# Laying x out in memory by blocks, eight copies of each row, for a three-layer interaction network

## Chip, cores and metric

The kernel runs on one core of a Trainium2 chip. The metric is the device time of one execution in microseconds, as the median of three runs.

## What is computed

The reference is a compressed interaction network: each layer multiplies every field of x with every field of the previous layer's output and contracts the products with a weight. x is 2048 x 39 x 16 in fp32; three layers of 128 outputs; half of the first two layers' outputs feed the next layer.

```python
for i, (W, b) in enumerate(zip(Ws, bs)):
    Wr = W.reshape(F0, Fk, L)                      # F0 = 39, Fk = 39, 64, 64; L = 128
    z = jnp.einsum('bfd,bgd->bfgd', x, h)          # h = x at first
    cur = jax.nn.relu(jnp.einsum('bfgd,fgl->bld', z, Wr) + b[None, :, None])
    if i != n - 1:
        h, direct = cur[:, :L // 2], cur[:, L // 2:]
    else:
        direct = cur
    outs.append(direct)
return jnp.concatenate(outs, axis=1).sum(-1)       # sum over d
```

## The kernel before

The columns (batch times d, 32,768 of them) are worked in 64 blocks of 512. For each block VectorE multiplies rows of x, spread over the partitions, with h in tiles of 128 (or 117) products by 512 columns; ScalarE rounds most products to a high part, GpSimd or VectorE subtracts it for a low part, and TensorE contracts high and low parts (some tiles whole, in fp32) with the weights in PSUM. The blocks are pipelined: period v runs the second layer of block v, the rest of the third layer of block v-1, the first layer of block v+1 and most of the third layer of block v. `x_bc` (two buffers, five groups of four tiles) holds the even rows of x in each of the partitions 0 to 63 and the odd rows in 64 to 127; `x_g` and `x_f` (one buffer each) are the first layer's operands, `x_g` being x rotated by 0 to 19 rows, read from a doubled copy `x2` in memory. The queue of SyncE issues all loads in order, each after the products that free its buffer; the weights are staged in the second `x_bc` buffer and split there, so the second block's x is loaded after all three splits.

Of the kernel before, what the change touches and what calls it, by code (L numbers as in the profile page):

```python
# [6 lines left out]
F = 39  # L7
D = 16
B = 2048
L = 128  # L10
H = L // 2
NCOL = 512
BB = NCOL // D
NBLK = B // BB
KS = 3
P0 = KS * F
T0 = 7
K0_LAST = (20 - KS * (T0 - 1)) * F
T1 = (F + 1) // 2
# [17 lines left out]
NA = 3  # L37
X2_ROWS = 59
X2_CUTS = [0, 2 * NCOL, 4 * NCOL, NBLK * NCOL]

# [130 lines left out]
def build(nc, x_t, w0a_d, w0b_d, w1_d, w2_d, eye_d, b0_d, b1_d, b2_d, y_d):  # L171
# [6 lines left out]
    with ExitStack() as ctx:  # L178
# [3 lines left out]
        def sem(name):  # L182
            return ctx.enter_context(nc.semaphore(name))


        x2 = nc.dram_tensor("x2", (X2_ROWS, B * D), fp32, kind="Internal").ap()

# [6 lines left out]

        x_bc = sb("x_bc", [128, 2, T1, NCOL])
        x_f = sb("x_f", [P0, NCOL])
        x_g = sb("x_g", [P0, T0, NCOL])
# [8 lines left out]
        stage = x_bc[:, 1, :, :].rearrange("p t n -> p (t n)")  # L206
        at_b, at_1 = T0 * L, 2 * T0 * L
        at_2 = at_1 + len(SPLIT_TILES[1]) * L
        stage0 = stage[0:P0, 0:at_b].rearrange("p (t l) -> p t l", l=L)
        stage0_b = stage[0:P0, at_b:at_1].rearrange("p (t l) -> p t l", l=L)  # L210
        stage12 = {1: stage[:, at_1:at_2].rearrange("p (t l) -> p t l", l=L),
                   2: stage[:, at_2:at_2 + len(SPLIT_TILES[2]) * L].rearrange("p (t l) -> p t l", l=L)}

# [4 lines left out]
        z_psum = ctx.enter_context(nc.psum_tensor("z_psum", [128, 2, NCOL], fp32))  # L218

        w0_loaded, w1_loaded, w2_loaded = sem("w0_loaded"), sem("w1_loaded"), sem("w2_loaded")  # L220
        w_f_loaded, bias_loaded = sem("w_f_loaded"), sem("bias_loaded")
        w0_summed, w_high, w_low = sem("w0_summed"), sem("w_high"), sem("w_low")
        x2_made = [sem(f"x2_made{i}") for i in range(len(X2_CUTS) - 1)]
        x_loaded = [[sem(f"x_loaded{g}_{i}") for i in range(2)] for g in range(NGROUP)]
# [18 lines left out]
        def k_rows(s, t):  # L243
            return 128 if s.layer else K0_LAST if t == T0 - 1 else P0


        def load_x(sp, b, par, g):
            for half in range(2):
                rows = x_t[2 * GROUP * g + half:min(2 * GROUP * (g + 1), F):2, bass.ds(b * NCOL, NCOL)]
                n = rows.shape[0]  # L250
                sp.dma_start(x_bc[64 * half:64 * half + 64, par, GROUP * g:GROUP * g + n, :],  # L251
                             rows.unsqueeze(0).to_broadcast([64, n, NCOL])).then_inc(x_loaded[g][par], 16)
                if n < GROUP:
                    sp.dma_start(x_bc[64 * half:64 * half + 64, par, T1 - 1:T1, :],
                                 x_t[F - 1:F, bass.ds(b * NCOL, NCOL)].unsqueeze(0).to_broadcast([64, 1, NCOL])
                                 ).then_inc(x_loaded[g][par], 16)

        def x_count(g, half):
            return (48 if g == NGROUP - 1 else 32) * (half + 1)

        def load_x_pairs(sp, b):
            for j in range(KS):
                sp.dma_start(x_f[j * F:(j + 1) * F, :], x_t[:, bass.ds(b * NCOL, NCOL)]).then_inc(x_f_loaded, 16)
            for j in range(KS):
                cols = x2[j:j + F, bass.ds(b * NCOL, NCOL)]
                src = bass.AP(tensor=cols.tensor, offset=cols.offset, ap=[cols.ap[0], [KS * B * D, T0], [1, NCOL]])
                sp.dma_start(x_g[j * F:(j + 1) * F, :, :], src).then_inc(x_g_loaded, 16)

        def make_x2(eng, n):
            lo, hi = X2_CUTS[n], X2_CUTS[n + 1]  # L270
            eng.dma_start(x2[0:F, lo:hi], x_t[:, lo:hi]).then_inc(x2_made[n], 16)
            eng.dma_start(x2[F:X2_ROWS, lo:hi], x_t[0:X2_ROWS - F, lo:hi]).then_inc(x2_made[n], 16)

        def sp_period(sp, p):
            first, last = p.known and p.v == 0, p.known and p.v == NBLK - 1
            if first:
                sp.wait_ge(x2_made[1], 32)
            if not (p.known and p.v < 2):
                sp.wait_ge(x2_made[2], 32)
            if first:  # L280
                sp.wait_ge(z_made, upto(p, last_of(p, 0, 0)))
                load_x_pairs(sp, 1)
            elif not last:
                for g in range(NA, NGROUP):
                    done = max(n for n, s in enumerate(p.slots) if s.ahead == -1 and s.tiles[-1] < GROUP * (g + 1))
                    sp.wait_ge(z_made, upto(p, done))
                    load_x(sp, p.v + 1, 1 - p.par, g)
            if not p.known or p.v + 2 < NBLK:
                sp.wait_ge(z_made, upto(p, last_of(p, 0, 1)))
                load_x_pairs(sp, p.v + 2)  # L290
                for g in range(NA):
                    done = max(n for n, s in enumerate(p.slots) if s.layer == 2 and s.ahead == 0 and s.tiles[-1] < GROUP * (g + 1))
                    sp.wait_ge(z_made, upto(p, done))
                    load_x(sp, p.v + 2, p.par, g)
# [6 lines left out]
        def _(sp):  # L301
            sp.wait_ge(x2_made[0], 32)
            load_x_pairs(sp, 0)
            for n, (lo, hi) in enumerate(runs(WHOLE_TILES[1])):
                at = WHOLE_TILES[1].index(lo)
                sp.dma_start(w_f[1][:, at:at + hi - lo, :], w1_d[:, lo:hi, :]).then_inc(w_f_loaded, 16)
            for lo, hi in runs(SPLIT_TILES[1]):
                at = SPLIT_TILES[1].index(lo)
                sp.dma_start(stage12[1][:, at:at + hi - lo, :], w1_d[:, lo:hi, :]).then_inc(w1_loaded, 16)
            for g in range(NGROUP):  # L310
                load_x(sp, 0, 0, g)
            for lo, hi in runs(SPLIT_TILES[2]):
                at = SPLIT_TILES[2].index(lo)
                sp.dma_start(stage12[2][:, at:at + hi - lo, :], w2_d[:, lo:hi, :]).then_inc(w2_loaded, 16)
            for n, (lo, hi) in enumerate(runs(WHOLE_TILES[2])):
                at = WHOLE_TILES[2].index(lo)
                sp.dma_start(w_f[2][:, at:at + hi - lo, :], w2_d[:, lo:hi, :]).then_inc(w_f_loaded, 16)
            sp.wait_ge(w_low, 3)
            for g in range(NGROUP):
                load_x(sp, 1, 1, g)  # L320
            for v in range(2):
                sp_period(sp, Period(v, 0, v))
            with sp.Fori(1, NBLK // 2 - 1) as i:
                for par in range(2):
                    sp_period(sp, Period(2 * i + par, i, par))
            for v in (NBLK - 2, NBLK - 1):
                sp_period(sp, Period(v, v // 2, v % 2))
# [53 lines left out]
        def pe_period(pe, p):  # L381
            late = None
            for pos, s in enumerate(p.slots):
                if p.known and p.v == 0:
# [3 lines left out]
                    if s.layer == 1 and s.tiles[0] == 0:  # L388
                        pe.wait_ge(w_high, 2)
                        pe.wait_ge(w_low, 2)  # L390
                        pe.wait_ge(w_f_loaded, 16 * (len(runs(WHOLE_TILES[1])) + len(runs(WHOLE_TILES[2]))))
                    if s.layer == 2 and s.tiles[0] == 0:
                        pe.wait_ge(w_high, 3)
                        pe.wait_ge(w_low, 3)
                m = pe_high(pe, p, pos)
                if s.kind == "F":
# [38 lines left out]
        def act_copy_x_f(act, b):  # L435
            act.wait_ge(x_f_loaded, 48 * (b + 1))
            nc.scalar.activation(x_f_psum[0:P0, :], x_f[:, :], ACT.Copy).then_inc(x_f_copied, 1)  # L437
# [68 lines left out]
        def _(act):  # L506
            make_x2(act, 0)
            act.dma_start(stage0, w0a_d).then_inc(w0_loaded, 16)
            act.dma_start(stage0_b, w0b_d).then_inc(w0_loaded, 16)
            for n, b_d in enumerate((b0_d, b1_d, b2_d)):  # L510
                act.dma_start(bias[:, n:n + 1], b_d.rearrange("(p a) -> p a", a=1)).then_inc(bias_loaded, 16)
            act_copy_x_f(act, 0)
            act_split_w(act, 0)
            for n in range(1, len(X2_CUTS) - 1):
                make_x2(act, n)
            for v in range(2):
# [10 lines left out]
        def dve_product(dve, p, pos):  # L527
# [16 lines left out]
            if s.layer == 0:  # L544
                if s.tiles[0] == 0:
                    dve.wait_ge(x_f_copied, b + 1)
                    dve.wait_ge(x_g_loaded, 48 * (b + 1))
                in0 = x_g[:, tiles[0]:tiles[-1] + 1, :]
                in1 = x_f_psum[0:P0, :].unsqueeze(1).to_broadcast([P0, len(tiles), NCOL])
            else:  # L550
                par = (p.par + s.ahead) % 2
                if s.layer == 1:
                    if s.tiles[0] == 0:
                        dve.wait_ge(h1_ready, 2 * (b + 1))
                    for g in range(NGROUP):
                        if any(t // GROUP == g for t in tiles) and not any(t // GROUP == g for t in range(tiles[0])):
                            dve.wait_ge(x_loaded[g][par], x_count(g, p.half))
                    h = h1
# [147 lines left out]
```

## Time and profile before

| | |
|---|---|
| median of 3 runs | 2569.28 us (2568.36 to 2569.77) |
| the profiled execution, its time / its span | 2570.84 us / 2569.0 us |
| TensorE (PE) busy | 2283.3 us, 89% |
| GpSimd (POOL) busy | 2128.9 us, 83% |
| VectorE (DVE) busy | 2020.2 us, 79% |
| ScalarE (ACT) busy | 1479.7 us, 58% |
| moved by transfers | 471.77 MB in 261,172 packets, 184 GB/s |
| main queue's packets, share of the 16 engines' span | 96.9% |

A busy share is an average over the start, the steady stretch and the tail. The share of a queue is the time that its packets took, over 16 times the span; it says how long they were under way, and not that anything waited for them.

### The profile page before, as it was taken

Reading aid. Unit: us, or ns where it says so; the run is one execution under the profiler, and the core shown is the slowest. Engines: PE = TensorE matmul, PEld = TensorE weight load, DVE = VectorE, ACT = ScalarE, POOL = GpSimd, SP = SyncE. Lnnn points to the kernel's source line nnn. Section 1 sums busy time; section 2 is a strip of 40 time slices with the busy share of each in tenths; the row PEclk is TensorE's granted clock in tenths of the full one; section 3 lists DMA queues with packets and bytes.
Section 4 is the critical chain, followed back from the end, with each engine's and each line's share of the span. In section 5 each row is a group of like instructions: output and inputs, shape, how many; then the busy total and the mean of one; then the engine's idle time right before and its main releaser. Section 6 shows DMA issues by size and latency. Waiting matters only on the chain.

```text
span 2569.0 us, 34013 instructions
## 1 busy us (share of the span) xinstructions
PE 2283.3 (89%) x8256; PEld 1537.8 (60%) x8256; DVE 2020.2 (79%) x1222; ACT 1479.7 (58%) x1670; POOL 2128.9 (83%) x900
## 2 busy tenths in 40 slices
PE   1389999999999999999999999999999999999998
PEld 0256666666666666666666666666666666666665
DVE  2288888888888888888887887887887887887886
ACT  1156556656656656656556556655655656656655
POOL 0188888888888888888888888888888888888888
PEclk8699999999999999999999999999999999999999
DMA  8799999999999999999999999999999999999991
GB/s 241 156 171 184 189 188 186 187 188 186 189 189 186 187 189 186 189 184 190 190 185 187 189 185 190 185 185 188 188 177 188 203 179 180 188 183 190 196 189 34
DMA packets 261172, 471.77 MB, mean 184 GB/s; under 512 B 35407, under 2 KB 36303, under 8 KB 261039
## 3 DMA queue, kind: packets, MB, share of 16 engines
q1 hardware_dynamic: 260160, 463.02, 96.9%
q10 hardware_dynamic: 997, 8.57, 0.9%
q8 instruction: 6, 0.10, 0.0%
q14 instruction: 9, 0.07, 0.0%
HBM read 469.42 MB, written 9.83 MB: 187 GB/s over the span
## 4 chain that ended last, share of the span: by engine, by line
DVE 35%; PE 19%; issue 16%; ACT 15%; POOL 9%; SPq 3%; DMA 2%; DVEq 1%; ACTq 0%; POOLq 0%
DVE z L565 26%; ACT z_h L448 12%; POOL z_l L575 9%; PE acc L356 8%; PE acc L363 6%; DVE z_l L575 6%; PE acc L377 5%; DVE z_psum L565 3%; ACT h L453 3%; SPq L251 2%; DMA x_g<-x 1%; DMA x_bc<-in_W 1%; ACT direct L457 0%; DVEq L539 0%; ACTq L446 0%
## 5 line engine op out<-in xcount | busy, mean ns | idle before, releaser
L575 POOL TENSOR_TENSOR z_l<-z,z_h 128x1024 fp32r<-128x1024 f32 (+1 forms) x896 | 2128.7, 2402 | 435.8 <-ACT z_h L448 428.2
L565 DVE TENSOR_TENSOR z<-x_bc,h 128x2048 f32<-128x2048 f32 x576 | 1309.0, 2282 | 334.2 <-PE acc L377 182.2
L448 ACT ACTIVATE z_h<-z 128x1024 fp32r<-128x1024 f32 (+1 forms) x896 | 920.6, 1055 | 899.5 <-DVE z L565 897.9
L363 PE MATMUL acc<-z_h,w_h 128*128 128x512 f32 (+2 forms) x2240 | 903.5, 403 | 281.1 <-ACT z_h L448 240.9
L363 PE MATMUL acc<-z_h,w_l 128*128 128x512 f32 (+2 forms) x2240 | 887.2, 396 | 0.0
L377 PE MATMUL acc<-z_l,w_h 128*128 128x512 f32 (+2 forms) x2240 | 842.1, 455 | 1.3 <-POOL z_l L575 1.3
L356 PE MATMUL acc<-z,w_f 128*128 128x512 f32 (+1 forms) x1536 | 722.5, 593 | 0.0
L363 PEld LDWEIGHTS acc<-z_h,w_h 128*128 128x128 f32 (+2 forms) x2240 | 422.0, 188 | 435.0 <-ACT z_h L448 260.4
L377 PEld LDWEIGHTS acc<-z_l,w_h 128*128 128x128 f32 (+2 forms) x2240 | 412.8, 189 | 278.0 <-POOL z_l L575 113.8
L363 PEld LDWEIGHTS acc<-z_h,w_l 128*128 128x128 f32 (+2 forms) x2240 | 423.0, 189 | 94.9
L356 PEld LDWEIGHTS acc<-z,w_f 128*128 128x128 f32 (+1 forms) x1536 | 290.7, 189 | 219.6 <-issue 185.0
L575 DVE TENSOR_TENSOR z_l<-z_psum,z_h 128x1024 fp32r<-128x1024 f32 (+2 forms) x256 | 278.3, 1087 | 146.8 <-ACT z_h L448 112.8
L448 ACT ACTIVATE z_h<-z_psum 128x1024 fp32r<-128x1024 f32 (+2 forms) x256 | 234.6, 917 | 105.2 <-DVE z_psum L565 98.4
L565 DVE TENSOR_TENSOR z_psum<-x_bc,h 128x1024 f32<-128x1024 f32 x128 | 156.6, 1223 | 3.6 <-DMA x_bc<-in_x_t 3.6
L565 DVE TENSOR_TENSOR z<-x_g,x_f_psum 117x2048 f32<-117x2048 f32 x64 | 146.2, 2284 | 0.0
L565 DVE TENSOR_TENSOR z_psum<-x_g,x_f_psum 117x1024 f32<-117x1024 f32 (+1 forms) x128 | 123.0, 961 | 27.8 <-DMA x_g<-x 25.6
L462 ACT ACTIVATE h<-acc,bias 64x512 f32<-64x512 f32 x128 | 83.2, 650 | 4.3 <-PE acc L377 1.1
L453 ACT ACTIVATE h<-acc,bias 64x512 f32<-64x512 f32 x128 | 82.2, 642 | 2.0 <-PE acc L377 0.4
L598 DVE TENSOR_REDUCE y_sum<-direct 128x64 f32<-128x1024 f32 (+1 forms) x64 | 77.2, 1206 | 0.0
L437 ACT ACTIVATE x_f_psum<-x_f 117x512 f32<-117x512 f32 x64 | 38.6, 603 | 38.8 <-DMA x_f<-in_x_t 37.3
L472 ACT ACTIVATE direct<-acc,bias 128x512 f32<-128x512 f32 x64 | 43.7, 683 | 5.6 <-PE acc L377 5.6
L457 ACT ACTIVATE direct<-acc,bias 64x512 f32<-64x512 f32 x64 | 43.9, 687 | 1.6
(13 smaller groups left out, 57.2 us busy)
## 6 DMA issues: line engine op xcount, KB each, us to landing
x_bc<-in_x_t SPq DMA_DIRECT2D x576, 512.0 KB, 19.3
x_g<-x SPq DMA_DIRECT2D x192, 546.0 KB
x_bc<-in_x_t SPq DMA_DIRECT2D x64, 384.0 KB, 10.0
x_f<-in_x_t SPq DMA_DIRECT2D x192, 78.0 KB
x_bc<-in_x_t SPq DMA_DIRECT2D x64, 128.0 KB, 10.5
x<-in_x_t ACTq DMA_DIRECT2D x1, 4680.0 KB
x<-in_x_t ACTq DMA_DIRECT2D x1, 2400.0 KB
out_y<-y_sum SPq DMA_DIRECT2D x128, 16.0 KB, 16.9
```

Source lines behind the costliest of these rows:

```text
L251: sp.dma_start(x_bc[64 * half:64 * half + 64, par, GROUP * g:GROUP * g + n, :], rows.unsqueeze(0).to_broadcast([64, n, NCOL])).then_inc(x_ ...
L356: m = nc.tensor.matmul(a[:, :], w_f[s.layer][0:k, w, :], z_of(s)[0:k, j, :], start=t == 0, stop=False)
L363: m = nc.tensor.matmul(a[:, :], part[s.layer][0:k, w, :], z_h[0:k, slot, j, :], start=t == 0 and part is w_h, stop=False)
L377: m = nc.tensor.matmul(a[:, :], w_h[s.layer][0:k, w, :], z_l[0:k, slot, j, :], start=False, stop=t == (T1 if s.layer else T0) - 1)
L448: nc.scalar.activation(z_h[0:r, slot, 0:n, :], z_of(s)[0:r, 0:n, :], ACT.Copy).then_inc(zh_made, 1)
L453: nc.scalar.activation(h2[p.par][H * half:H * half + H, :], acc[0][0:H, :], ACT.Relu, bias=bias[0:H, 1:2]).then_inc(h2_ready, 1)
L457: nc.scalar.activation(direct[0:H, 0, :], acc[0][H:L, :], ACT.Relu, bias=bias[H:L, 1:2]).then_inc(drained[0], 1)
L462: nc.scalar.activation(h1[H * half:H * half + H, :], acc[0][0:H, :], ACT.Relu, bias=bias[0:H, 0:1]).then_inc(h1_ready, 1)
L472: nc.scalar.activation(direct[:, 1, :], a[:, :], ACT.Relu, bias=bias[:, 2:3]).then_inc(drained[1], 1)
L565: nc.vector.tensor_tensor(out, in0, in1, ALU.mult).then_inc(z_made, len(mine))
L575: engine.tensor_tensor(z_l[0:r, lo, 0:n, :], z_of(s)[0:r, 0:n, :], z_h[0:r, hi, 0:n, :], ALU.subtract).then_inc(done, 1)
L598: nc.vector.tensor_reduce(y_sum[:, p.par, 0:n, :], direct[:, 0:n, :].rearrange("p a (b d) -> p a b d", d=D), AX.X, ALU.add).then_inc(summe ...
```

## The change

A block of x is now laid out in memory four blocks before its use: `x_halves` holds, for each block, eight copies of the even rows and eight of the odd rows, and `x_pairs` holds 59 rows (the 39 and again the first 20). A group of `x_bc` is then one transfer into 128 partitions with 8 KB in a row (before: two of 64 partitions with 2 KB rows, and more for the last group). `x_g` is one transfer of 14 KB a partition (before: three with 2 KB rows), with the partitions and the weight's rows in another order, and `x_f` one (before: three). The first weight is reordered in memory by six transfers ahead of its two loads. The staged weights lie at the end of the second `x_bc` buffer, so that each group of the second block waits only for the splits that lie under it, and that block's `x_g` and `x_f` are loaded ahead of its groups. The second layer no longer waits for the third layer's whole weights. The order of the loads at the start differs too.

```diff
-        x2 = nc.dram_tensor("x2", (X2_ROWS, B * D), fp32, kind="Internal").ap()
+        x_halves = nc.dram_tensor("x_halves", (NBLK, 2 * COPIES, T1, NCOL), fp32, kind="Internal").ap()
+        w0_rows = nc.dram_tensor("w0_rows", (2, F, KS * T0, L), fp32, kind="Internal").ap()
+        x_pairs = nc.dram_tensor("x_pairs", (NBLK, PAIR_ROWS, NCOL), fp32, kind="Internal").ap()
...
+        at_2 = T1 * NCOL - len(SPLIT_TILES[2]) * L
+        at_1 = at_2 - len(SPLIT_TILES[1]) * L
+        at_b = at_1 - T0 * L
+        at_a = at_b - T0 * L
...
+        def weights_in(g):
+            end = GROUP * (g + 1) * NCOL
+            return 3 if end > at_2 else 2 if end > at_1 else 1 if end > at_a else 0
...
+        def lay_out(queue, b, par):
+            cols = x_t[:, bass.ds(b * NCOL, NCOL)]
             for half in range(2):
-                rows = x_t[2 * GROUP * g + half:min(2 * GROUP * (g + 1), F):2, bass.ds(b * NCOL, NCOL)]
-                n = rows.shape[0]
-                sp.dma_start(x_bc[64 * half:64 * half + 64, par, GROUP * g:GROUP * g + n, :],
-                             rows.unsqueeze(0).to_broadcast([64, n, NCOL])).then_inc(x_loaded[g][par], 16)
...
+                rows = cols[half:F:2, :].unsqueeze(0)
+                n = T1 - half
+                queue.dma_start(x_halves[bass.ds(b, 1), COPIES * half:COPIES * (half + 1), 0:n, :][0],
+                                rows.to_broadcast([COPIES, n, NCOL])).then_inc(laid_out[par], 16)
+            queue.dma_start(x_halves[bass.ds(b, 1), COPIES:2 * COPIES, T1 - 1, :][0],
+                            cols[F - 1:F, :].to_broadcast([COPIES, NCOL])).then_inc(laid_out[par], 16)
+            queue.dma_start(x_pairs[bass.ds(b, 1), 0:F, :][0], cols).then_inc(laid_out[par], 16)
+            queue.dma_start(x_pairs[bass.ds(b, 1), F:PAIR_ROWS, :][0], cols[0:PAIR_ROWS - F, :]).then_inc(laid_out[par], 16)
+
+        def load_x(queue, b, par, g):
+            rows = x_halves[bass.ds(b, 1), :, GROUP * g:GROUP * (g + 1), :][0].rearrange("c t n -> c (t n)")
+            queue.dma_start(x_bc[:, par, GROUP * g:GROUP * (g + 1), :].rearrange("p t n -> p (t n)"),
+                            rows.unsqueeze(1).to_broadcast([2 * COPIES, 64 // COPIES, GROUP * NCOL])
+                            ).then_inc(x_loaded[g][par], 16)
...
+        def load_x_pairs(queue, b):
+            rows = x_pairs[bass.ds(b, 1), :, :]
+            queue.dma_start(x_f[:, :], bass.AP(tensor=rows.tensor, offset=rows.offset,
+                                               ap=[[NCOL, F], [0, KS], [1, NCOL]])).then_inc(x_f_loaded, 16)
+            queue.dma_start(x_g[:, :, :], bass.AP(tensor=rows.tensor, offset=rows.offset,
+                                                  ap=[[NCOL, F], [T0 * NCOL, KS], [1, T0 * NCOL]])
+                            ).then_inc(x_g_loaded, 16)
...
         def sp_period(sp, p):
...
+            more = not p.known or p.v + 2 < NBLK
+            if more:
+                sp.wait_ge(laid_out[p.par], layouts(p.half + 1))
+            if not p.known or p.v + LAYOUT_AHEAD < NBLK:
+                lay_out(sp, p.v + LAYOUT_AHEAD, p.par)
             if first:
                 sp.wait_ge(z_made, upto(p, last_of(p, 0, 0)))
                 load_x_pairs(sp, 1)
+                for g in range(NGROUP):
+                    if weights_in(g):
+                        sp.wait_ge(w_low, weights_in(g))
+                    load_x(sp, 1, 1, g)
...
         def _(sp):
-            sp.wait_ge(x2_made[0], 32)
+            lay_out(sp, 0, 0)
+            lay_out(sp, 1, 1)
+            sp.wait_ge(laid_out[0], layouts(0))
             load_x_pairs(sp, 0)
...
+            load_w(sp, 1, True)
+            load_x(sp, 0, 0, 0)
+            load_w(sp, 1, False)
+            for g in range(1, NGROUP):
                 load_x(sp, 0, 0, g)
...
-            sp.wait_ge(w_low, 3)
-            for g in range(NGROUP):
-                load_x(sp, 1, 1, g)
+            load_w(sp, 2, True)
+            load_w(sp, 2, False)
+            sp.wait_ge(laid_out[1], layouts(0))
+            for b in (2, 3):
+                lay_out(sp, b, b % 2)
...
                     if s.layer == 1 and s.tiles[0] == 0:
...
-                        pe.wait_ge(w_f_loaded, 16 * (len(runs(WHOLE_TILES[1])) + len(runs(WHOLE_TILES[2]))))
+                        pe.wait_ge(w_f_loaded[1], 16 * len(runs(WHOLE_TILES[1])))
...
         def _(act):
-            make_x2(act, 0)
-            act.dma_start(stage0, w0a_d).then_inc(w0_loaded, 16)
-            act.dma_start(stage0_b, w0b_d).then_inc(w0_loaded, 16)
+            for n, w in enumerate((w0a_d, w0b_d)):
+                for j in range(KS):
+                    act.dma_start(w0_rows[n, :, j:KS * T0:KS, :], w[j * F:(j + 1) * F, :, :]).then_inc(w0_laid_out, 16)
+            act.wait_ge(w0_laid_out, 32 * KS)
+            for n, to in enumerate((stage0, stage0_b)):
+                act.dma_start(to, w0_rows[n].rearrange("f (j t) l -> (f j) t l", j=KS)).then_inc(w0_loaded, 16)
...
             act_copy_x_f(act, 0)
             act_split_w(act, 0)
-            for n in range(1, len(X2_CUTS) - 1):
-                make_x2(act, n)
```

## Rows read from the trace of the kernel before

**Rows 1.** Stretches (us): busy us and instructions of PE to POOL; clock, DMA share, GB/s
```profile
0.00:40.00 40.00, 2.38 (x5) 1.50 (x6) 6.85 (x7) 5.02 (x7) 0.51 (x5) 1.00 0.80 257
260.00:1500.00 1240.00, 1147.63 (x4169) 773.80 (x4168) 1016.47 (x614) 743.67 (x839) 1075.79 (x454) 1.00 1.01 188
```

**Rows 2.** Waits of VectorE, 300 to 2500 us: total us, times, longest us
```profile
DVE z L565 <- PE acc L377: 167.5, 58, 3.0
DVE z L565 <- POOL z_l L575: 124.0, 57, 2.2
DVE z_l L575 <- ACT z_h L448: 103.2, 57, 1.8
```

**Rows 3.** Chain of waits, 0 to 130 us: start us, us, what
```profile
103.92 22.48 DMA x_g<-x
...
126.52 1.24 DVE z_psum L565
```

More of the change, by code:

```diff
@@ L17 @@
 T0 = 7
-K0_LAST = (20 - KS * (T0 - 1)) * F
 T1 = (F + 1) // 2
@@ L37 @@
 NA = 3
-X2_ROWS = 59
-X2_CUTS = [0, 2 * NCOL, 4 * NCOL, NBLK * NCOL]
+PAIR_ROWS = 59
+LAYOUT_DMAS = 5
+COPIES = 8
+LAYOUT_AHEAD = 4
 @dataclass(frozen=True)
@@ L206, in build @@
         stage = x_bc[:, 1, :, :].rearrange("p t n -> p (t n)")
-        at_b, at_1 = T0 * L, 2 * T0 * L
-        at_2 = at_1 + len(SPLIT_TILES[1]) * L
-        stage0 = stage[0:P0, 0:at_b].rearrange("p (t l) -> p t l", l=L)
+        at_2 = T1 * NCOL - len(SPLIT_TILES[2]) * L
+        at_1 = at_2 - len(SPLIT_TILES[1]) * L
+        at_b = at_1 - T0 * L
+        at_a = at_b - T0 * L
+        stage0 = stage[0:P0, at_a:at_b].rearrange("p (t l) -> p t l", l=L)
         stage0_b = stage[0:P0, at_b:at_1].rearrange("p (t l) -> p t l", l=L)
         stage12 = {1: stage[:, at_1:at_2].rearrange("p (t l) -> p t l", l=L),
-                   2: stage[:, at_2:at_2 + len(SPLIT_TILES[2]) * L].rearrange("p (t l) -> p t l", l=L)}
+                   2: stage[:, at_2:T1 * NCOL].rearrange("p (t l) -> p t l", l=L)}
+        def weights_in(g):
+            end = GROUP * (g + 1) * NCOL
+            return 3 if end > at_2 else 2 if end > at_1 else 1 if end > at_a else 0
         acc = [ctx.enter_context(nc.psum_tensor(f"acc{i}", [128, NCOL], fp32)) for i in range(2)]
@@ L218, in build @@
         z_psum = ctx.enter_context(nc.psum_tensor("z_psum", [128, 2, NCOL], fp32))
+        w0_laid_out = sem("w0_laid_out")
         w0_loaded, w1_loaded, w2_loaded = sem("w0_loaded"), sem("w1_loaded"), sem("w2_loaded")
-        w_f_loaded, bias_loaded = sem("w_f_loaded"), sem("bias_loaded")
+        w_f_loaded, bias_loaded = [None, sem("w1_f_loaded"), sem("w2_f_loaded")], sem("bias_loaded")
         w0_summed, w_high, w_low = sem("w0_summed"), sem("w_high"), sem("w_low")
-        x2_made = [sem(f"x2_made{i}") for i in range(len(X2_CUTS) - 1)]
+        laid_out = [sem("laid_out_even"), sem("laid_out_odd")]
         x_loaded = [[sem(f"x_loaded{g}_{i}") for i in range(2)] for g in range(NGROUP)]
@@ L243, in k_rows @@
         def k_rows(s, t):
-            return 128 if s.layer else K0_LAST if t == T0 - 1 else P0
-        def load_x(sp, b, par, g):
+            return 128 if s.layer else P0
+        def lay_out(queue, b, par):
+            cols = x_t[:, bass.ds(b * NCOL, NCOL)]
             for half in range(2):
-                rows = x_t[2 * GROUP * g + half:min(2 * GROUP * (g + 1), F):2, bass.ds(b * NCOL, NCOL)]
-                n = rows.shape[0]
-                sp.dma_start(x_bc[64 * half:64 * half + 64, par, GROUP * g:GROUP * g + n, :],
-                             rows.unsqueeze(0).to_broadcast([64, n, NCOL])).then_inc(x_loaded[g][par], 16)
[L253 to L272, printed above, removed]
+                rows = cols[half:F:2, :].unsqueeze(0)
+                n = T1 - half
+                queue.dma_start(x_halves[bass.ds(b, 1), COPIES * half:COPIES * (half + 1), 0:n, :][0],
+                                rows.to_broadcast([COPIES, n, NCOL])).then_inc(laid_out[par], 16)
@@ new lines, in lay_out, with layouts @@
+            queue.dma_start(x_halves[bass.ds(b, 1), COPIES:2 * COPIES, T1 - 1, :][0],
+                            cols[F - 1:F, :].to_broadcast([COPIES, NCOL])).then_inc(laid_out[par], 16)
+            queue.dma_start(x_pairs[bass.ds(b, 1), 0:F, :][0], cols).then_inc(laid_out[par], 16)
+            queue.dma_start(x_pairs[bass.ds(b, 1), F:PAIR_ROWS, :][0], cols[0:PAIR_ROWS - F, :]).then_inc(laid_out[par], 16)
+        def layouts(half):
+            return 16 * LAYOUT_DMAS * (half + 1)
+        def load_x(queue, b, par, g):
[3 more added lines that the diff above has]
+                            ).then_inc(x_loaded[g][par], 16)
@@ new lines, in x_count @@
+        def x_count(half):
+            return 16 * (half + 1)
+        def load_x_pairs(queue, b):
[5 more added lines that the diff above has]
+                            ).then_inc(x_g_loaded, 16)
@@ L274, in sp_period, with load_w @@
+        def load_w(queue, n, split):
+            tiles = (SPLIT_TILES if split else WHOLE_TILES)[n]
+            done = ([None, w1_loaded, w2_loaded] if split else w_f_loaded)[n]
+            for lo, hi in runs(tiles):
+                at = tiles.index(lo)
+                to = stage12[n] if split else w_f[n]
+                queue.dma_start(to[:, at:at + hi - lo, :], [None, w1_d, w2_d][n][:, lo:hi, :]).then_inc(done, 16)
         def sp_period(sp, p):
             first, last = p.known and p.v == 0, p.known and p.v == NBLK - 1
-            if first:
-                sp.wait_ge(x2_made[1], 32)
@@ L278, in sp_period @@
-            if not (p.known and p.v < 2):
-                sp.wait_ge(x2_made[2], 32)
+            more = not p.known or p.v + 2 < NBLK
[3 more added lines that the diff above has]
+                lay_out(sp, p.v + LAYOUT_AHEAD, p.par)
             if first:
@@ L287, in sp_period @@
                     load_x(sp, p.v + 1, 1 - p.par, g)
-            if not p.known or p.v + 2 < NBLK:
+            if more:
                 sp.wait_ge(z_made, upto(p, last_of(p, 0, 1)))
@@ L301, in _ @@
         def _(sp):
-            sp.wait_ge(x2_made[0], 32)
+            lay_out(sp, 0, 0)
+            lay_out(sp, 1, 1)
+            sp.wait_ge(laid_out[0], layouts(0))
             load_x_pairs(sp, 0)
[L304 to L309, printed above, removed]
-            for g in range(NGROUP):
-                load_x(sp, 0, 0, g)
[L312 to L317, printed above, removed]
-            sp.wait_ge(w_low, 3)
-            for g in range(NGROUP):
-                load_x(sp, 1, 1, g)
+            load_w(sp, 1, True)
+            load_x(sp, 0, 0, 0)
+            load_w(sp, 1, False)
+            for g in range(1, NGROUP):
+                load_x(sp, 0, 0, g)
+            load_w(sp, 2, True)
[3 more added lines that the diff above has]
+                lay_out(sp, b, b % 2)
             for v in range(2):
                 sp_period(sp, Period(v, 0, v))
-            with sp.Fori(1, NBLK // 2 - 1) as i:
+            with sp.Fori(1, NBLK // 2 - 2) as i:
                 for par in range(2):
                     sp_period(sp, Period(2 * i + par, i, par))
-            for v in (NBLK - 2, NBLK - 1):
+            for v in range(NBLK - 4, NBLK):
                 sp_period(sp, Period(v, v // 2, v % 2))
@@ L394, in pe_period @@
                         pe.wait_ge(w_low, 3)
+                        pe.wait_ge(w_f_loaded[2], 16 * len(runs(WHOLE_TILES[2])))
                 m = pe_high(pe, p, pos)
@@ L435, in act_copy_x_f @@
         def act_copy_x_f(act, b):
-            act.wait_ge(x_f_loaded, 48 * (b + 1))
+            act.wait_ge(x_f_loaded, 16 * (b + 1))
             nc.scalar.activation(x_f_psum[0:P0, :], x_f[:, :], ACT.Copy).then_inc(x_f_copied, 1)
@@ L546, in dve_product @@
                     dve.wait_ge(x_f_copied, b + 1)
-                    dve.wait_ge(x_g_loaded, 48 * (b + 1))
+                    dve.wait_ge(x_g_loaded, 16 * (b + 1))
                 in0 = x_g[:, tiles[0]:tiles[-1] + 1, :]
@@ L556, in dve_product @@
                         if any(t // GROUP == g for t in tiles) and not any(t // GROUP == g for t in range(tiles[0])):
-                            dve.wait_ge(x_loaded[g][par], x_count(g, p.half))
+                            dve.wait_ge(x_loaded[g][par], x_count(p.half))
                     h = h1
```

## The prediction

> In the steady stretch the kernel is bound by its engines' hand-offs. From 260 to 1500 us TensorE is busy for 1147.63 of 1240 us, and what VectorE waits for between 300 and 2500 us is TensorE, GpSimd and ScalarE, once a block each, never a transfer [rows 1, 2]. With 4169 of 8256 matmuls in 1240 us, at 129 a block, a block takes 38.4 us there; 64 of them are 2456 us, so about 113 us of the run are start and tail [rows 1].
>
> The change acts mainly on that start. The second block's first layer begins only at 126.5 us, behind a 22.5 us transfer of its operand, which is issued at 104 us, after that block's five groups of x and their wait for the last weight split [rows 3]. It now goes ahead of those groups, but behind the layout of the third block. The copy of all of x into x2 (about 7.7 MB) is replaced by 0.78 MB a block. What must move before that operand is, in bytes, two and later three layouts, the first weights twice, 5.2 MB of x and 2.6 MB of weights: about 13 MB with the operand, 50 to 70 us at 257 to 188 GB/s [rows 1], plus some 10 us of latencies and issue. So that layer should start near 71 us: about 55 us saved. The steady period should stay.
>
> The transfers need watching: they already fill the queues at 188 GB/s, and 10% more bytes need about 212 GB/s; the start reached 257 GB/s at a share of 0.80 with mixed transfers [rows 1], and the larger pieces should run at least that fast. The strongest way to the other side is that they don't: at 188 GB/s 8.1 MB take 43 us a block, and the kernel would take about 2800 us.
>
> I predict 2514 us, with 2492 to 2542 as the range; the chances are 0.86 faster, 0.04 within 0.2% and 0.10 slower.

## The result and the profile after

The kernel after takes 2524.49 us (median of 4 runs, 2523.75 to 2526.72) against 2568.82 us before: a ratio of 0.9828, with a 95% interval from 0.9811 to 0.9845. Ratios leave out executions that were more than 1.5% above the fastest of the same kernel. The two profiled executions have spans of 2521.9 and 2569.0 us, 47.1 us apart.

The stretches after (columns as in [rows 1]) show where the gain is not. From 260 to 1500 us there are 4175 matmuls against 4169 of [rows 1]. What has changed there is the transfers: 208 GB/s at a share of 0.84, where before it was 188 GB/s at 1.01.

```profile
0.00:40.00 40.00, 2.78 (x6) 1.80 (x7) 7.15 (x7) 5.10 (x7) 0.91 (x5) 1.00 0.89 225
...
260.00:1500.00 1240.00, 1148.43 (x4175) 774.66 (x4173) 1019.07 (x616) 744.90 (x842) 1075.10 (x453) 1.00 0.84 208
```

VectorE makes one sum a block. From 300 to 2460 us these are its sums before, and then after (count, shortest, median and longest in ns, and the first and last start in us): 55 blocks in 2109.9 and in 2109.7 us, so a block takes the same 38.4 us.

```profile
L598 DVE TENSOR_REDUCE y_sum<-direct x56: 1211/1214/1217, 328.4 to 2438.3; 128x64 f32<-128x1024 f32 x56
```
```profile
L628 DVE TENSOR_REDUCE y_sum<-direct x56: 1211/1214/1215, 319.9 to 2429.6; 128x64 f32<-128x1024 f32 x56
```

VectorE's waits after, from 300 to 2460 us, are those of [rows 2] in the same order: the steady stretch still waits for engines and never for a transfer.

```profile
DVE z L595 <- PE acc L405: 161.6, 56, 3.0
DVE z L595 <- POOL z_l L605: 121.7, 56, 2.2
DVE z_l L605 <- ACT z_h L477: 101.4, 56, 1.8
```

The gain is in the start. The timeline of VectorE after (start, us, engine, line, operation, count, and in brackets the idle time before it and what ended it) has the second block's first layer at 79.36 us; before it was at 126.52 us [rows 3]. That is 47.16 us, the whole difference of the spans.

```profile
62.46 1.22 DVE L595 TENSOR_TENSOR z_psum<-x_bc,h 128x1024 f32<-128x1024 f32 x1
76.00 1.23 DVE L605 TENSOR_TENSOR z_l<-z_psum,z_h 128x1024 fp32r<-128x1024 f32 x1 [12.32 <-PE acc L405]
79.36 1.23 DVE L595 TENSOR_TENSOR z_psum<-x_g,x_f_psum 117x1024 f32<-117x1024 f32 x1 [2.13 <-DMA x_g<-x_pairs]
```

What stood longest ahead of that layer is not `x_g`. The timeline of TensorE before shows it idle for 37 us ahead of the second layer, and again for 25 us in its middle, for ScalarE:

```profile
83.04 0.76 PE L363 MATMUL acc<-z_h,w_h 128*128 128x512 f32 x1 [36.99 <-DMA w_f<-in_W]
...
117.73 0.79 PE L363 MATMUL acc<-z_h,w_h 128*128 128x512 f32 x1 [25.36 <-ACT z_h L448]
```

The timeline of ScalarE before says why. It works in program order, and in the middle of the first block's second layer its program splits the third layer's weights and then copies the second block's `x_f`. It stood 32.54 us at that copy, with rounding work of the first block behind it:

```profile
81.87 1.70 ACT L433 ACTIVATE w_h<-x_bc 128x1792 fp32r<-128x1792 f32 x1 [10.64 <-DMA x_bc<-in_W]
116.11 0.60 ACT L437 ACTIVATE x_f_psum<-x_f 117x512 f32<-117x512 f32 x1 [32.54 <-DMA x_f<-in_x_t]
```

After, both come sooner: the split of the weights by 23 us, the copy of `x_f` by 44.8 us.

```profile
58.78 1.70 ACT L462 ACTIVATE w_h<-x_bc 128x1792 fp32r<-128x1792 f32 x1 [5.26 <-DMA x_bc<-in_W]
71.34 0.60 ACT L466 ACTIVATE x_f_psum<-x_f 117x512 f32<-117x512 f32 x1 [10.86 <-DMA x_f<-x_pairs]
```

### The profile page after: what moved, and what is told of

Same layout as the page of the kernel before. It is cut to its first block, busy times and chain, and to the rows that moved or that the text cites. A ratio compares the mean times of both kernels' runs of the same rounds, so it can differ in the third digit from the quotient of the medians.

```text
span 2521.9 us, 33523 instructions
## 1 busy us (share of the span) xinstructions
PE 2280.2 (90%) x8256; PEld 1537.0 (61%) x8256; DVE 2019.9 (80%) x1222; ACT 1479.6 (59%) x1670; POOL 2127.7 (84%) x900
## 4 chain that ended last, share of the span: by engine, by line
DVE 36%; PE 19%; issue 17%; ACT 16%; POOL 10%; DVEq 1%; DMA 1%; ACTq 0%; POOLq 0%
DVE z L595 26%; ACT z_h L477 12%; POOL z_l L605 10%; PE acc L384 8%; DVE z_l L605 6%; PE acc L391 6%; PE acc L405 5%; DVE z_psum L595 3%; ACT h L482 3%; DMA x_bc<-w_rows 1%; DMA w_rows<-in_w0b 0%; ACT direct L486 0%; DVEq L569 0%; ACTq L475 0%; ACTq L538 0%
## 5 line engine op out<-in xcount | busy, mean ns | idle before, releaser
L391 PE MATMUL acc<-z_h,w_h 128*128 128x512 f32 (+1 forms) x2240 | 901.8, 403 | 237.0 <-ACT z_h L477 234.6
L391 PE MATMUL acc<-z_h,w_l 128*128 128x512 f32 (+1 forms) x2240 | 888.0, 396 | 0.0
L405 PE MATMUL acc<-z_l,w_h 128*128 128x512 f32 (+1 forms) x2240 | 840.3, 454 | 1.3 <-POOL z_l L605 1.3
L391 PEld LDWEIGHTS acc<-z_h,w_h 128*128 128x128 f32 (+1 forms) x2240 | 422.1, 188 | 389.4 <-ACT z_h L477 249.7
L405 PEld LDWEIGHTS acc<-z_l,w_h 128*128 128x128 f32 (+1 forms) x2240 | 412.6, 189 | 277.3 <-POOL z_l L605 114.5
L391 PEld LDWEIGHTS acc<-z_h,w_l 128*128 128x128 f32 (+1 forms) x2240 | 422.5, 189 | 95.9
```

Of the source, the lines that this page charges most:

```text
L391: m = nc.tensor.matmul(a[:, :], part[s.layer][0:k, w, :], z_h[0:k, slot, j, :], start=t == 0 and part is w_h, stop=False)
L405: m = nc.tensor.matmul(a[:, :], w_h[s.layer][0:k, w, :], z_l[0:k, slot, j, :], start=False, stop=t == (T1 if s.layer else T0) - 1)
```

## Experiments: what held the start

The theory was that ScalarE's wait for `x_f`, which the order of the loads sets, held the start. Its rivals were TensorE's wait for the weights, and the number and size of the transfers.

### The second block's operand ahead of its groups of x, in the kernel before

```diff
 (SyncE's program, at the start)
+            first = Period(0, 0, 0)
+            sp.wait_ge(z_made, upto(first, last_of(first, 0, 0)))
+            load_x_pairs(sp, 1)
             sp.wait_ge(w_low, 3)
             for g in range(NGROUP):
                 load_x(sp, 1, 1, g)
 (and in the first period)
-                sp.wait_ge(z_made, upto(p, last_of(p, 0, 0)))
-                load_x_pairs(sp, 1)
```

> The kernel before, with one thing of the change: the second block's x_f and x_g are issued right after the third layer's weights, ahead of that block's five groups of x. Theory A (the place of these two transfers in the queue held the start: ScalarE, in order, stood 32.5 us for x_f until 116 us, and VectorE then 4.5 us for x_g): x_f lands by about 85 us, TensorE still starts the second layer at 83 us, where it waits for the third layer's whole weights, and the second block's first layer starts near 97 us instead of 126.5; about 29 us less, 2540 us. Rival B (the gain is that fewer bytes and larger pieces move at the start): the order does nothing, 2569 us.

Measured: 2541.09 us, ratio 0.9889 (0.9873 to 0.9906), span 2540.4. ScalarE copies `x_f` at 84.40 us and the layer starts at 96.44 us; first its timeline, then VectorE's:

```profile
84.40 0.60 ACT L439 ACTIVATE x_f_psum<-x_f 117x512 f32<-117x512 f32 x1 [0.98 <-DMA x_f<-in_x_t]
```
```profile
96.44 1.23 DVE L567 TENSOR_TENSOR z_psum<-x_g,x_f_psum 117x1024 f32<-117x1024 f32 x1 [0.91 <-DMA x_g<-x]
```

So three moved lines, with the old layout and the old transfers, give 28.6 of the 47.1 us of the spans. The rival, that the order does nothing, is refuted.

### The split wait for the weights alone, in the kernel before

```diff
-   pe.wait_ge(w_f_loaded, 16 * (len(runs(WHOLE_TILES[1])) + len(runs(WHOLE_TILES[2]))))
+   pe.wait_ge(w_f_loaded[1], 16 * len(runs(WHOLE_TILES[1])))
...
+   pe.wait_ge(w_f_loaded[2], 16 * len(runs(WHOLE_TILES[2])))      # ahead of the third layer
```

> The kernel before, with one other thing of the change: the second layer waits for its own whole weights only, no longer for the third layer's. Theory A: TensorE's 37.0 us wait is gone and it starts the second layer at 57 to 60 us, but ScalarE still stands at x_f until about 116 us, so the second block's first layer starts near 126 us again: no gain, 2567 to 2570 us. Rival C (this wait of 37.0 us held the start): 20 to 37 us less, 2532 to 2549 us.

Measured: 2568.90 us, ratio 0.9998 (0.9989 to 1.0008). TensorE starts the second layer at 61.83 instead of 83.04 us, and then waits 45.25 us for ScalarE until the time at which it went on before. Its timeline:

```profile
61.83 0.77 PE L363 MATMUL acc<-z_h,w_h 128*128 128x512 f32 x1 [15.06 <-ACT z_h L449]
...
117.78 0.80 PE L363 MATMUL acc<-z_h,w_h 128*128 128x512 f32 x1 [45.25 <-ACT z_h L449]
```

A wait of 37 us was taken away and nothing was gained: it lay beside the wait of ScalarE and ended before it.

### Both, in the kernel before

The two edits above together.

> The kernel before, with both: x_f and x_g of the second block ahead of its groups of x, and the split wait for the whole weights. Theory A: ScalarE gets past the third layer's weights and x_f at about 85 us, and the second block's first layer starts near 91 us: about 36 us less, 2533 us, so that the layout with its larger pieces and fewer bytes would be worth about 9 us of the 44. Rival B: no more than the runs with one of them, 2569 us.

Measured: 2540.15 us, ratio 0.9890 (0.9873 to 0.9906), span 2538.3: no measurable gain over the order alone, where 7 us were expected. The layer starts at 93.84 us, after 5.11 us of waiting for `x_g`, not near 91. ScalarE is held at the split of the third layer's weights, which it starts at 80.46 us, 22 us later than in the kernel after. About 16 us of the spans (2538.3 against 2521.9) were thus still to be explained.

### The operand behind the groups again, in the kernel after

```diff
-                load_x_pairs(sp, 1)
                 for g in range(NGROUP):
                     if weights_in(g):
                         sp.wait_ge(w_low, weights_in(g))
                     load_x(sp, 1, 1, g)
+                load_x_pairs(sp, 1)
```

> The kernel after, with x_f and x_g of the second block issued behind that block's five groups of x, as before the change; all else is as after. Theory A: they land behind 5.2 MB more, near 98 us, and the second block's first layer starts near 98 us instead of 79.4: about 2541 us. Rival B (the layout and its transfers gave the gain): 2524 us.

Measured: 2548.10 us, ratio to the kernel before 0.9919 (0.9902 to 0.9935), span 2546.1. ScalarE waits 33.74 us for `x_f` and the layer starts at 101.78 us, some 4 us later than expected:

```profile
95.86 0.60 ACT L466 ACTIVATE x_f_psum<-x_f 117x512 f32<-117x512 f32 x1 [33.74 <-DMA x_f<-x_pairs]
```

Seen from this side the order is worth 24.2 us of the spans, and the rest of the change 22.9.

### The copy into x2 left out, in the kernel before with both edits

```diff
-X2_CUTS = [0, 2 * NCOL, 4 * NCOL, NBLK * NCOL]
+X2_CUTS = [0, 2 * NCOL]
...
-                cols = x2[j:j + F, bass.ds(b * NCOL, NCOL)]
+                cols = x2[j:j + F, bass.ds(par * NCOL, NCOL)]
```

> The kernel before with x_f and x_g of the second block ahead of its groups of x and with the split wait for the weights (which took 2540 us), and without the copy of the blocks behind the second into x2 (about 7.1 MB at the start): x_g of every block is read from the first two blocks' part of x2 instead, so the first layer's products of the later blocks are of the wrong columns, with as many bytes loaded. Theory E (the 16 us that the kernel after is still ahead come from that copy, which the change moves out of the start): the third layer's weights land at 50 to 60 us instead of 80, the second block's first layer starts at 68 to 78 us instead of 93.8, and the time is 2514 to 2524 us. Rival F (the larger pieces bring x and the weights in sooner at the start): 2538 us or little less.

The waits for the copy's later parts go with it. Measured: 2513.60 us, ratio 0.9787 (0.9770 to 0.9803), span 2510.6, 27.7 us under the run with both edits. The split of the third layer's weights starts at 54.24 instead of 80.46 us and the layer at 68.61 instead of 93.84 us; ScalarE's timeline, then VectorE's:

```profile
54.24 1.70 ACT L432 ACTIVATE w_h<-x_bc 128x1792 fp32r<-128x1792 f32 x1 [9.93 <-DMA x_bc<-in_W]
```
```profile
68.61 1.23 DVE L562 TENSOR_TENSOR z_psum<-x_g,x_f_psum 117x1024 f32<-117x1024 f32 x1 [5.58 <-DMA x_g<-x]
```

With the old transfers the start is now shorter than in the kernel after, so larger pieces aren't needed for it. The copy moved beside the loads of the start and cost it 25.2 us up to that layer, and the kernel 27.7 us. The change takes the copy out. The kernel after is still 11.3 us of the spans behind this run; that its own five layouts at the start are the reason is tried in part by the next run.

### The operand ahead of the later layouts, in the kernel after

```diff
 (in the first period)
             if first:
-                sp.wait_ge(z_made, upto(p, last_of(p, 0, 0)))
-                load_x_pairs(sp, 1)
                 for g in range(NGROUP):
...
 (SyncE's program, at the start)
             sp.wait_ge(laid_out[1], layouts(0))
+            first = Period(0, 0, 0)
+            sp.wait_ge(z_made, upto(first, last_of(first, 0, 0)))
+            load_x_pairs(sp, 1)
             for b in (2, 3):
                 lay_out(sp, b, b % 2)
```

> The kernel after, with x_f and x_g of the second block issued ahead of the layouts of the third, fourth and fifth block instead of behind them; all else is as after. If these layouts hold the first layer of the second block (it started at 79.4 us, 8 us later than forecast), x_f lands at about 57 us, that layer starts at 66 to 70 us and the time is 2512 to 2518 us. If the second block's groups of x, which stay where they are in the queue, then become what the second layer waits for, or if something else held it, the time stays at 2520 to 2525 us.

Measured: 2519.88 us, ratio to the kernel before 0.9805 (0.9789 to 0.9821), span 2518.8. The layer starts at 67.48 us, 11.9 us sooner than in the kernel after, but only 3.1 us of the spans are left of it. Already by the third block's first layer 3.3 us are left (112.85 instead of 116.16 us), and of the 8.6 us lost until there 4.7 are waits of VectorE for transfers that are now late, two groups of the second block's x and the third block's `x_g`. Its timeline:

```profile
97.84 2.29 DVE L596 TENSOR_TENSOR z<-x_bc,h 128x2048 f32<-128x2048 f32 x1 [2.03 <-DMA x_bc<-x_halves]
...
102.51 2.29 DVE L596 TENSOR_TENSOR z<-x_bc,h 128x2048 f32<-128x2048 f32 x1 [1.25 <-DMA x_bc<-x_halves]
...
112.85 1.23 DVE L596 TENSOR_TENSOR z_psum<-x_g,x_f_psum 117x1024 f32<-117x1024 f32 x1 [1.39 <-DMA x_g<-x_pairs]
```

So the layouts do hold the operand, as the first half of the expectation had it, and waits for the transfers behind it take 4.7 of the 11.9 us back, which is near to what the second had.

## Experiments: what made room for the layout's bytes

A block now moves 10% more bytes, in a stretch that the queues filled before. Three runs change how the groups of x are read. All have a gap of 64 bytes behind each row of `x_halves`, so that pieces are 2 KB, as before the change. The transfers of `x_g` stay as in the kernel after.

### Pieces of 2 KB, one transfer a tile

```diff
-            queue.dma_start(x_bc[:, par, GROUP * g:GROUP * (g + 1), :].rearrange("p t n -> p (t n)"),
-                            rows.unsqueeze(1).to_broadcast([2 * COPIES, 64 // COPIES, GROUP * NCOL])
+            for t in range(GROUP * g, GROUP * (g + 1)):
+                rows = x_halves[bass.ds(b, 1), :, t, 0:NCOL][0]
+                queue.dma_start(x_bc[:, par, t, :],
+                                rows.unsqueeze(1).to_broadcast([2 * COPIES, 64 // COPIES, NCOL])
...
```

> The kernel after, with a gap of 64 bytes behind each 2 KB row of x_halves and with four transfers for a group of x, each of one tile into 128 partitions: as many bytes move, in pieces of 2 KB instead of 8 KB. Theory A (transfers don't set the steady period; the larger pieces make the room in which the layout's bytes are moved): the transfers' share rises from 0.84 to 0.95 to 1.0, the period stays at 38.3 us or grows by less than 1 us, 2524 to 2580 us. Rival D (with 2 KB pieces the rate stays at 188 GB/s and 8.1 MB take 43 us a block): about 2800 us.

Measured: 2519.27 us, ratio to the kernel before 0.9805 (0.9789 to 0.9821). The steady period stays at 38.4 us, as theory A has it, but the share of the main queue does not rise: from 700 to 1500 us it is 73.8% here, against 84.6% in the kernel after and 101.1% before (columns: packets, MB, share). The transfers' view of the run:

```profile
q1 hardware_dynamic: 80733, 166.31, 73.8%
```

The same view of the kernel after, and then of the kernel before:

```profile
q1 hardware_dynamic: 35422, 166.33, 84.6%
```
```profile
q1 hardware_dynamic: 84286, 150.12, 101.1%
```

Both the theory and its rival had the cause in the size of the pieces, and both were wrong in that. The 5 us of the spans by which this run is ahead of the kernel after (2516.9 against 2521.9) come at the start, where the layer begins at 72.83 instead of 79.36 us.

### One row for all partitions

```diff
 (against the run before)
-                rows = x_halves[bass.ds(b, 1), :, t, 0:NCOL][0]
+                rows = x_halves[bass.ds(b, 1), 0:1, t, 0:NCOL][0]
```

> The run with 2 KB pieces and one transfer for each tile of x (2519 us, the transfers' share 0.73 to 0.74 at 207 to 208 GB/s), with one change: all 128 partitions read the same copy of one row, where there 16 copies were read by 8 partitions each. Layout, bytes, pieces and transfers are as there; left out is that the partitions 64 to 127 should hold the odd rows and that the second copy onward be read. Theory G (many readers of one row slow each other, and the copies spread them): the share goes back to 0.95 to 1.0 or VectorE begins to wait for x, 2519 to 2800 us. Rival H (128 partitions in one transfer, or the order of x in memory, made the transfers faster): the share stays at 0.72 to 0.76 and the time at 2517 to 2522 us.

Measured: 2518.99 us, ratio 0.9804 (0.9788 to 0.9820), and a share of 73.0%. In the steady stretch the eight copies are not what made room either.

### Two transfers of 64 partitions

```diff
 (against the kernel after)
-            queue.dma_start(x_bc[:, par, GROUP * g:GROUP * (g + 1), :].rearrange("p t n -> p (t n)"),
-                            rows.unsqueeze(1).to_broadcast([2 * COPIES, 64 // COPIES, GROUP * NCOL])
...
+            for half in range(2):
+                rows = x_halves[bass.ds(b, 1), COPIES * half, GROUP * g:GROUP * (g + 1), 0:NCOL]
+                queue.dma_start(x_bc[64 * half:64 * half + 64, par, GROUP * g:GROUP * (g + 1), :],
+                                rows.to_broadcast([64, GROUP, NCOL])).then_inc(x_loaded[g][par], 16)
```

> The kernel after, with a gap of 64 bytes behind each 2 KB row of x_halves, and with each group of x loaded as before the change: two transfers of 64 partitions, in pieces of 2 KB, each partition reading the same copy of its half's rows, from the new layout; result and layout are whole. Theory H (what made the transfers faster is that one transfer fills 128 partitions): the share goes from 0.73 back to 0.95 to 1.0 or above, and where the 8 MB a block no longer fit in 38.3 us the period grows: 2519 to 2800 us, with waits of VectorE for x in the latter case. Rival I (the rows of a block lie together in memory, or the first layer's operand in one transfer): the share stays at 0.70 to 0.80 and the time at 2517 to 2525 us.

Measured: 2596.79, 2601.05, 2630.40 and 2646.38 us; the ratio of the first three to the kernel before is 1.0177 (1.0098 to 1.0255): slower than before the change. From 260 to 1500 us the transfers have a share of 0.97 and TensorE does 4038 matmuls instead of 4175, so a block takes 39.6 us. VectorE now waits for `x_g` in nearly every block (its waits from 300 to 2450 us):

```profile
260.00:1500.00 1240.00, 1139.94 (x4038) 752.45 (x4037) 984.55 (x594) 719.84 (x812) 1040.04 (x439) 0.98 0.97 201
```
```profile
DVE z_psum L595 <- DMA x_g<-x_pairs: 112.6, 53, 3.4
```

So the room goes when the 128 partitions in one transfer go. The run also has four tiles a transfer where the run before it had one; the kernel after has four tiles and 128 partitions, at a share of 0.84, but in pieces of 8 KB, and four tiles into 128 partitions in pieces of 2 KB were not measured.

How fast the groups themselves move is seen in a stretch of the start, where the queues are full and the second block's groups are next in them. These lines (columns as in [rows 1]) are of the run with halves, of the kernel after, of the run with one transfer a tile and of the one with one row:

```profile
92.00:104.00 12.00, 12.00 (x37) 8.20 (x36) 9.36 (x7) 7.11 (x9) 9.45 (x4) 0.81 1.06 215
```
```profile
80.00:92.00 12.00, 9.87 (x37) 6.55 (x36) 10.19 (x8) 8.34 (x10) 6.14 (x4) 1.00 1.03 225
```
```profile
74.00:86.00 12.00, 9.88 (x35) 6.23 (x34) 9.84 (x8) 7.73 (x9) 5.32 (x4) 1.00 1.06 298
```
```profile
74.00:86.00 12.00, 9.88 (x35) 6.23 (x34) 10.00 (x8) 7.71 (x9) 5.67 (x3) 1.00 1.07 264
```

Single tiles into 128 partitions move at 298 GB/s and halves at 215, but the kernel after's own groups at only 225. For 5.24 MB a block 225 instead of 215 GB/s is 1.1 us (an estimate), while the transfers' share of a block is 32 us in the kernel after (0.84 of 38.4) and 38 us with halves (0.97 of 39.6). So most of the room in the kernel after is not in the rate of its groups alone. Its `x_g`, one transfer where three were, is a candidate: between the landing of the second block's `x_f` and that of its `x_g`, 283 GB/s moved in the kernel after (72 to 79 us), 202 with halves behind it (76 to 87 us), and 178 in the old form (58 to 68 us in the run without the copy into x2). The forms of `x_g` and of the groups were not tried apart.

## Why the prediction was right about the time, and where its steps failed

**The main cause.** The second block's first layer starts at 79.4 us instead of 126.5, and those 47 us are the whole gain of the profiled spans (2569.0 to 2521.9). Before, ScalarE, which works in program order, stood 32.5 us until 116 us at the copy of that block's `x_f`, a small operand of the first layer that was queued behind 5.2 MB of the same block's x; the first block's second layer could not go on behind it. Moving that block's two first-layer operands, `x_f` and `x_g`, ahead of its x, with nothing else changed, took the kernel from 2569 to 2541 us; moving them back behind it in the kernel after took that from 2524 to 2548 us. The rest comes from the copy of all of x that used to be made at the start: with it left out as well (`x_g` of the later blocks was then read from the first two blocks' part, with as many bytes), the split of the third layer's weights started at 54 instead of 80 us, and the kernel took 2514 us (instead of 2540 with the copy; in both the operands lay ahead of x and the second layer waited for its own weights alone). The change makes that copy block by block in the steady stretch and leaves about half of its bytes in the start (five layouts of 0.78 MB against 7.7 MB). The kernel after is 11.3 us of the spans behind the run without the copy. With the operands ahead of three of the layouts it got back 3.1 us, and with x read in 2 KB pieces 5.0 us, in separate runs. The remainder, the place of the staged weights and the order of the first loads were not tried apart.

**The forecast of a shorter start and an unchanged period** held. A block takes 38.4 us in both kernels, and VectorE's waits there are the same three. The forecast was 2514 us (2492 to 2542), and 2524.5 us were measured; the layer was forecast at 71 us and started at 79.4 us.

**The size of the queue ahead of the second block's operand was too small.** The forecast had about 13 MB, a rate of 188 to 257 GB/s and 10 us of latencies and issue. Five layouts of 0.78 MB, the first weights twice (1.7 MB), the first block's own operands (1.9 MB), its x (5.2 MB), the other weights (2.6 MB) and the operands in question (1.9 MB) are 17.2 MB; the forecast's own list, which left out the first block's operands, is 13.7 MB with three layouts and 15.3 with five. The start moved 229 GB/s up to 80 us, at which 17.2 MB take 75 us, and the measured 79.4 us are that and some 4 us. So the 4 MB that were missing cost 18 us, and a rate and latencies that were set too unfavourably gave about 10 back: that the layer came only 8 us late is in part luck. With the operands ahead of the last three layouts the layer started at 67.5 us, but the kernel took 2520 us, in part because the transfers behind them were then late (4.7 us of waits up to the third block's first layer).

**The wait that was named was the last one, but not the long one.** The forecast read the chain of waits: a 22.5 us transfer of `x_g` ended last. VectorE waited 4.5 us for it; ScalarE's 32.5 us for `x_f`, queued just ahead of it, ended 10 us sooner and had held TensorE and VectorE. Both moved together, so the sum survived. The chain shows what ended last, and not what would have been in its place.

**A 37 us wait of TensorE, which the forecast did not mention, was worth nothing.** The busiest engine stood 37.0 us in the start for the third layer's weights, and the change removed that wait as well. With this wait alone removed, TensorE started 21 us sooner, then stood 45 us for ScalarE, and the kernel took 2568.9 us.

**That larger pieces make the transfers faster was wrong; that the transfers would be faster was right.** The steady stretch went from 188 GB/s at a share of 1.01 to 208 GB/s at 0.84. (Ten per cent more than 188 is 207, and not the 212 that the forecast wrote; nothing hangs on it.) That is less than forecast: 257 GB/s at a share of 0.80, which the larger pieces were to reach at least, is 321 GB/s for a full share, and 208 at 0.84 is 248. With pieces of 2 KB again, in four transfers a group, the share fell further, to 0.74, and the kernel took 2519 us. With one row read by all 128 partitions, which leaves the odd rows out, it was 0.73 and 2519 us. With two transfers of 64 partitions for each group it was 0.97, a block took 39.6 us, VectorE waited for `x_g` in nearly every one, and the kernel was slower than before the change (2597 to 2646 us). That is the slower outcome that the forecast had named, with a cause that it had not, and far less than the 2800 us that it gave for it. So the room hung on 128 partitions in one transfer; by which of the transfers it was made stays open, as the groups alone moved at 225 GB/s in the kernel after and at 215 in halves, and only in single tiles at 298.

The Trainium skill, in "SBUF — State Buffer", section "Door 1: The DMA port swizzle", says that the partitions 0 to 63 reach only half of the ports by which transfers enter, and gives 196 GB/s for such a transfer of 1 MiB against 328 GB/s for 128 partitions. The trace agrees for 64 partitions and for single tiles (215 and 298 GB/s with the queues full of the second block's groups); it does not for the kernel after's groups of 1 MiB into 128 partitions, which moved at 225, and there the measurement decides. The Trainium skill, in "SBUF — State Buffer", section "Can I just issue two DMAs to hit both halves?", says that two transfers to the two halves don't run side by side; the 215 GB/s of the run with two transfers of 64 partitions fit that.

## What to carry to other kernels

At the start of a pipelined kernel, follow each engine's own program order to the first transfer that it stands at, and put the small operands that any engine waits for ahead of the large ones that are needed later; a wait that lies beside a longer one is worth nothing alone. Work for the whole run that is queued at the start (a copy, a layout) can be cut up and done in the steady stretch, if there is room in the queues; here the room was gone when each transfer into 128 partitions was made two of 64. A share of 1.0 cost nothing before the change, where no engine waited for a transfer, and a share of 0.97 with 10% more bytes did, where VectorE waited for `x_g`: look for the wait, and not at the share.

## What the runs showed of the hardware

- The same 8 MB a block took a share of 0.73 to 0.74 in 256 KB transfers of 128 partitions with 2 KB pieces, 0.84 in 1 MB transfers with 8 KB pieces, and 0.97 (of a longer period) in 512 KB transfers of 64 partitions with 2 KB pieces. With full queues the three forms moved 298, 225 and 215 GB/s. Why the 8 KB pieces are slower than the 2 KB ones was not tried; the 2 KB runs also have the gap of 64 bytes between the rows and four transfers for one.
- Whether 128 partitions read one row or 16 copies, by 8 partitions each, made no difference to the time and to the share of the steady stretch (2519 us both, 0.73 against 0.74), though with full queues 264 GB/s moved from one row and 298 from the copies: the eight copies that the change lays out bought no time in this form.
